# Attention scores built wholly in 32x32 TensorE tiles, and the last residual added by TensorE, in an eight-core two-layer decoder

### What does this kernel compute?

```python
Q, K, V = split_heads(q @ w_q.T + b_q), split_heads(k @ w_k.T + b_k), split_heads(v @ w_v.T + b_v)
scores = jnp.einsum('bhqd,bhkd->bhqk', Q, K) / np.sqrt(HD)      # HD = 8, NH = 16
scores = jnp.where(mask == 0, jnp.float32(-1e9), scores)
weights = jax.nn.softmax(scores, axis=-1)
out = jnp.einsum('bhqk,bhkd->bhqd', weights, V)
...
# last sublayer
gate, y = fp4_linear(x, w_gate), fp4_linear(x, w_up)
return x + fp4_linear(jax.nn.silu(gate) * y, w_down)
```

### What does the change do?

In `peaks` and `scores` the float32 product of queries and keys, and in `scores` also the bfloat16 product that subtracts the maxima, are cut by output rows: each 32x128 tile becomes four 32x32 tiles, as the mask's products were already. In `down` a product of the identity with `x` opens the bank, the six products of each sequence add to it, and ScalarE copies the sum to `x`; VectorE's addition `down_add` is gone. The order lists of tensor, vector, scalar and gpsimd are new throughout.

```diff
 def peaks(g, b):
...
-                for i, out in enumerate(outs):
-                    at = slice(i * RG, (i + 1) * RG)
-                    pe.matmul(out[:, 0:HPG * LC].rearrange("p (h k) -> p h k", h=HPG), one[at, g, b * L:(b + 1) * L],
-                              k_own[at, :, j * P:j * P + LC], start=False, stop=True,
-                              tile_position=(i * RG, 0)).then_inc(ranked, 1)
+                for c in range(U):
+                    for i, out in enumerate(outs):
+                        at, to = slice(i * RG, (i + 1) * RG), slice(c * RG, (c + 1) * RG)
+                        last = pe.matmul(out[to, 0:HPG * LC].rearrange("p (h k) -> p h k", h=HPG),
+                                         one[at, g, b * L + c * RG:b * L + (c + 1) * RG],
+                                         k_own[at, :, j * P:j * P + LC], start=False, stop=True,
+                                         tile_position=(i * RG, c * RG))
+                        if c == U - 1:
+                            last.then_inc(ranked, 1)
...
 def scores(g, b):
...
-                for i, out in enumerate(outs):
-                    pair = slice(i * RG, i * RG + 2)
-                    pe.matmul(out[:], lift[pair, :], shift_rows[pair, j % ROOMS, :], start=False, stop=False,
-                              tile_position=(i * RG, 0))
-                for i, out in enumerate(outs):
-                    at = slice(i * RG, (i + 1) * RG)
-                    pe.matmul(out[:].rearrange("p (h q) -> p h q", h=HPG), kT[at, j * P:(j + 1) * P],
-                              q_own[at, g % 2, :, b * L:(b + 1) * L], start=False, stop=True,
-                              tile_position=(i * RG, 0)).then_inc(scored, 1)
+                for c in range(U):
+                    for i, out in enumerate(outs):
+                        pair, to = slice(i * RG, i * RG + 2), slice(c * RG, (c + 1) * RG)
+                        pe.matmul(out[to, :], lift[pair, to], shift_rows[pair, j % ROOMS, :], start=False, stop=False,
+                                  tile_position=(i * RG, c * RG))
+                for c in range(U):
+                    for i, out in enumerate(outs):
+                        at, to = slice(i * RG, (i + 1) * RG), slice(c * RG, (c + 1) * RG)
+                        last = pe.matmul(out[to, :].rearrange("p (h q) -> p h q", h=HPG),
+                                         kT[at, j * P + c * RG:j * P + (c + 1) * RG],
+                                         q_own[at, g % 2, :, b * L:(b + 1) * L], start=False, stop=True,
+                                         tile_position=(i * RG, c * RG))
+                        if c == U - 1:
+                            last.then_inc(scored, 1)
...
             def down(g):
                 out = banks.take(pe, "down", g, (x5_ready, g + 1))
+                pe.wait_ge(x4_ready, g + 1)
+                pe.matmul(out[:, 0:W], ident, flat(rows(g)), start=True, stop=False)
                 for b in range(GB):
                     j = GB * g + b
                     pe.wait_ge(hT_ready, j + 1)
                     for f, n in enumerate(KC):
                         last = pe.matmul(out[:, b * P:(b + 1) * P], hT[0:n, j % 2, f, :], dnT[0:n, f, :],
-                                         start=(f == 0), stop=(f == 2))
+                                         start=False, stop=(b == GB - 1 and f == 2))
...
-            def down_add(g):
-                dve.wait_ge(down_made, g + 1)
-                dve.tensor_tensor(rows(g), paired(bank("down", g)), rows(g), ALU.add).then_inc(x5_ready, 1)
...
+            def down_copy(g):
+                act.wait_ge(down_made, g + 1)
+                act.copy(flat(rows(g)), bank("down", g)).then_inc(x5_ready, 1)
```

The end of TensorE's list keeps its shape; from `gates.0` on the places of the stages and their banks differ:

```diff
-        turn_hidden.21@2 down.2@5 turn_hidden.30@0 turn_hidden.31@6 down.3@3""",
+        down.0@1 turn_hidden.10@4 turn_hidden.11@0 turn_hidden.20@2 down.1@6 turn_hidden.21@4 down.2@5
+        turn_hidden.30@0 turn_hidden.31@1 down.3@3""",
```

More of the change, by code:

```diff
@@ L65 @@
         taps_sum@0 taps_spectrum@1 spectra.0@2 spectra.1@3 turn0.0@4 turn0.1@5 inverse.0@6 gates.0@7 gates.1@0
[L66 to L88, removed]
-        turn_hidden.21@2 down.2@5 turn_hidden.30@0 turn_hidden.31@6 down.3@3""",
+        inverse.1@1 mixes.0@2 mixes.1@4 keys.0@5 finals.0@3 keys.1@7 turn0.2@6 finals.1@0 spectra.2@1 gates.2@2
@@ new lines @@
+        rank_product@4 pen_move@3 pen_turn@6 any_rows@5 turn1.0@0 spectra.3@7 queries.0@1 inverse.2@4
+        peaks.00@5063 peaks.01@1247 mixes.2@5 inverse.3@0 turn1.1@6 turn0.3@5 mixes.3@3 queries.1@1 finals.2@0
+        gates.3@6 peaks.10@2541 peaks.11@0367 turn_shifts.0@2 values.0@5 values.1@2 values.2@4 turn1.2@1
+        values.3@5 finals.3@2 queries.2@0 scores.00@1345 peaks.20@6702 turn_shifts.1@1 weigh.00@3 turn1.3@4
+        peaks.21@6570 scores.01@2134 queries.3@6 kv_rows.0@5 turn_raw.00@7 scores.10@2013 peaks.30@4675
@@ new lines @@
+        weigh.01@2 turn_shifts.2@0 scores.11@4136 peaks.31@2075 weigh.10@4 turn_on.00@1 turn_raw.01@3
+        kv_rows.1@2 turn_raw.10@6 scores.20@0475 scores.21@3621 turn_shifts.3@0 turn_on.01@4 weigh.11@7
+        weigh.20@5 project.0@0 turn_on.10@4 turn_raw.11@3 turn_raw.20@6 scores.30@7504 scores.31@2361 weigh.21@7
+        weigh.30@5 turn_on.11@0 kv_sums.0@4 turn_raw.21@7 turn_raw.30@2 turn2.0@3 turn_on.20@5 project.1@0
+        turn_on.21@6 weigh.31@7 turn_on.30@1 project.2@4 turn_raw.31@0 ffn_hidden.0@3256 turn_on.31@7
@@ new lines @@
+        turn_weight.0@4 turn2.1@0 project.3@3 ffn_hidden.1@2170 turn_weight.1@5 lows.0@3 lows.1@6 turn2.2@2
+        ffn_out.0@4 ffn_out.1@1 turn2.3@7 ffn_hidden.2@0362 ffn_hidden.3@4710 lows.2@3 turn3.0@6 turn3.1@2
+        kv_sums.1@4 features.0@7 ffn_out.2@6 features.1@3 lows.3@2 energies.0@1 ffn_out.3@0 feature_rows.0@4
+        feature_rows.1@6 energies.1@7 turn_e.0@3 kv_rows.2@2 turn3.2@0 self_out.0@1 turn_e.1@4 features.2@3
+        turn_weight.2@6 turn3.3@7 self_out.1@0 feature_rows.2@1 features.3@4 energies.2@3 energies.3@7 turn4.0@0
@@ new lines @@
+        turn_e.2@2 lin_queries.0@4 self_out.2@5 feature_rows.3@3 kv_rows.3@1 turn_e.3@0 turn_weight.3@2
+        turn4.1@7 numerators.0@4 lin_queries.1@5 self_out.3@7 turn_weight.4@0 turn_weight.5@3 lin_out.0@5
+        turn_weight.6@7 turn4.2@4 kv_sums.2@1 lin_queries.2@6 numerators.1@2 numerators.2@4 lin_out.1@1
+        turn4.3@0 turn_weight.7@3 kv_sums.3@7 lin_queries.3@6 turn_weight.8@5 lin_out.2@2 numerators.3@0
+        lin_out.3@4 turn5.0@6 gate_up.00@71 gate_up.01@20 turn5.1@3 gate_up.10@56 gate_up.11@41 turn5.2@3
@@ L90 @@
+        gate_up.20@07 gate_up.21@61 turn_hidden.00@3 turn_hidden.01@2 turn5.3@7 gate_up.30@31 gate_up.31@75
+        down.0@1 turn_hidden.10@4 turn_hidden.11@0 turn_hidden.20@2 down.1@6 turn_hidden.21@4 down.2@5
+        turn_hidden.30@0 turn_hidden.31@1 down.3@3""",
     "vector": """
         value_clears.4 value_clears.5 value_clears.6 phases.0 phases.1 exponents phases.2 phases.3 phases.4
-        phases.5 phases.6 phases.7 stats0.0 state_weights moments0.0 oscillations guard0.0 shift0.0 stats0.1
+        phases.5 stats0.0 phases.6 phases.7 moments0.0 state_weights guard0.0 oscillations shift0.0 stats0.1
@@ L93 @@
         moments0.1 guard0.1 shift0.1 products.0 y_cos.0 products.1 y_cos.1 stats0.2 stats0.3 moments0.2
[L94 to L127, removed]
@@ L128 @@
-        down_add.0 down_add.1 down_add.2 down_add.3""",
+        moments0.3 split_biases.0 guard0.2 masks.0 gating.0 guard0.3 split_biases.1 shift0.2 masks.1 gating.1
+        masks.2 add0.0 shift0.3 masks.3 stats1.0 masks.4 moments1.0 w_peaks.0 w_peaks.1 guard1.0 add0.1
+        w_scales.0 products.2 shift1.0 stats1.1 value_clears.7 moments1.1 w_inverses.0 y_cos.2 any_copy
+        penT_copy pen_copy guard1.1 query_bias.0 products.3 shift1.1 w_scales.1 y_cos.3 w_inverses.1 peak.000
+        peak.001 peak.002 peak.003 peak.010 gating.2 peak.011 peak.012 query_bias.1 add0.2 peak.013 stats1.2
@@ new lines @@
+        shifts.0 moments1.2 shift_rests.0 guard1.2 peak.100 peak.101 shift1.2 peak.102 peak.103 gating.3
+        peak.110 peak.111 peak.112 peak.113 query_bias.2 add0.3 stats1.3 moments1.3 guard1.3 shifts.1
+        shift_rests.1 w_peaks.2 peak.200 shift1.3 peak.201 peak.202 peak.203 w_adding.0 peak.210 peak.211
+        peak.212 peak.213 shifts.2 w_taking.0 invert_sums.00 query_bias.3 query_own.20 normalize.00 query_own.21
+        key_features.0 w_scales.2 query_own.22 query_own.23 shift_rests.2 w_inverses.2 peak.300 peak.301
@@ new lines @@
+        peak.302 peak.303 w_adding.1 peak.310 peak.311 peak.312 peak.313 shifts.3 query_own.30 invert_sums.01
+        invert_sums.10 normalize.01 normalize.10 w_adding.2 shift_rests.3 query_own.31 query_own.32 query_own.33
+        add1.0 invert_sums.11 w_taking.1 invert_sums.20 normalize.11 normalize.20 key_features.1 w_taking.2
+        stats2.0 moments2.0 guard2.0 apply2.0 invert_sums.21 invert_sums.30 normalize.21 add1.1 normalize.30
```

(86 more changed lines are left out.)

### What did one profiled run look like?

One profiled execution on the slowest core, in us unless ns is written; L12 is line 12 of the kernel. 1 busy time (PEld: TensorE's weight loads), 2 busy tenths in 40 slices (PEclk: granted clock), 3 DMA queues, 4 the chain that ended last, 5 costly groups with the idle time before them and its releaser, 6 DMA issues.

```text
span 159.7 us, 3693 instructions; the slowest of 8 cores (157.8 to 159.7 us)
## 1 busy us (share of the span) xinstructions
PE 134.0 (84%) x1263; PEld 90.8 (57%) x1263; DVE 123.9 (78%) x428; ACT 112.5 (70%) x295; POOL 60.0 (38%) x98
## 2 busy tenths in 40 slices
PE   0298999999889999999999999997693488588883
PEld 0177574657245454748868777786572354355762
DVE  5749899999879984375558265679979999979791
ACT  3646799957986729978986999999727385636450
POOL 6117434830302500042147111422335457764900
PEclk9999999999999999999999999999879659879998
DMA  3998000000000000000000000000000000000003
GB/s 78 215 333 295 18 4 2 2 4 2 2 6 2 4 4 6 7 1 4 0 0 4 2 0 0 4 2 0 0 0 0 0 0 4 2 0 0 2 0 131
DMA packets 2738, 4.56 MB, mean 29 GB/s; under 512 B 736, under 2 KB 1920, under 8 KB 2720
## 3 DMA queue, kind: packets, MB, share of 16 engines
q1 hardware_dynamic: 2720, 4.33, 9.1%
HBM read 3.74 MB, written 0.52 MB: 27 GB/s over the span
## 4 chain that ended last, share of the span: by engine, by line
PE 41%; DVE 31%; ACT 16%; issue 5%; POOL 3%; DMA 1%; DVEq 0%
PE bank L674 5%; PE bank L659 4%; DVE n_st L252 3%; DVE nm L1027 3%; PE bank L719 3%; PE bank L837 3%; PE bank L857 3%; PE bank L627 3%; ACT xn L278 2%; ACT wide L1328 2%; DVE wide L1100 2%; ACT probs L1306 2%; PE bank L502 2%; ACT wide L1339 2%; PE bank L649 2%
## 5 line engine op out<-in xcount | busy, mean ns | idle before, releaser
L268 POOL TENSOR_TENSOR n_rs<-n_ve,neg_half 128x2 f32<-128x2 f32 x28 | 20.2, 725 | 62.6 <-DVE n_ve L263 50.3
L278 ACT ACTIVATE xn<-x,n_nb,n_rs 128x128 f32<-128x128 f32 x40 | 17.5, 491 | 5.7 <-DVE n_nb L272 5.6
L1306 ACT ACTIVATE probs<-bank 120x512 f32<-120x512 f32 x32 | 17.0, 606 | 6.0 <-PE bank L659 5.0
L1027 DVE TENSOR_REDUCE nm<-bank 128x4 f32<-128x480 f32 x32 | 19.2, 647 | 1.6 <-PE bank L627 1.6
L837 PE MATMUL bank<-guT,xT 128*128 128x352 f32 x32 | 13.8, 588 | 4.2 <-ACT xT L1231 4.2
L1231 ACT COPY xT<-bank 128x256 f32<-128x256 f32 x24 | 8.8, 374 | 7.5 <-PE bank L485 7.4
L837 PEld LDWEIGHTS bank<-guT,xT 128*128 128x128 f32 x32 | 7.5, 247 | 9.2 <-issue 5.6
L252 DVE BATCH_NORM_STATS2 n_st<-x 128x6 f32<-128x128 f32 x48 | 11.2, 276 | 0.3
L971 DVE TENSOR_TENSOR x<-bank,x 128x256 f32<-128x256 f32 x12 | 5.0, 420 | 8.1 <-PE bank L700 5.4
L1465 POOL TENSOR_TENSOR x<-x,all_rows 128x256 f32<-128x256 f32 x12 | 8.6, 744 | 1.3 <-ACT xn L278 1.3
L627 PE MATMUL bank<-k_own,one 32*128 32x480 f32 x64 | 8.7, 613 | 0.0
(11 more groups left out here) (217 smaller groups left out, 373.9 us busy)
## 6 DMA issues: line engine op xcount, KB each, us to landing
...
```

The costliest lines, as they stand in the source:

```text
L268: pool.tensor_tensor(self.rs[:, g, :], self.ve[:, g, :], self.half[:], ALU.pow).then_inc(self.rstd_ready, 1)
L278: last = act.activation(out[:, b, :], x[:, b, :], ACT.Identity, bias=self.nb[:, g, b:b + 1], scale=self.rs[:, g, b:b + 1])
L1027: dve.tensor_reduce(nm[:, g, b, HPG * i:HPG * (i + 1)], banks.of["peak", u][:, 0:HPG * LC].rearrange("p (h k) -> p h k", h=HPG), AX.X, ALU ...
L1306: act.activation(probs[:, j % 2, 4 * i:4 * i + 4, :].rearrange("p h q -> p (h q)"), banks.of["score", u][0:LC, :], ACT.Exp, scale=float(HD ...
```

### What were the times without the change?

| | us |
|---|---|
| median of 2 runs | 161.66 (161.57 to 161.76) |
| profiled execution, its own time | 161.51 |
| span of the slowest core in it (core 5) | 159.7 |
| spans of all cores | 157.8 to 159.7 |
| busy: PE, PEld, DVE | 134.0 (84%), 90.8 (57%), 123.9 (78%) |
| busy: ACT, POOL | 112.5 (70%), 60.0 (38%) |
| shares of the chain that ended last: PE, DVE, ACT, issue | 41%, 31%, 16%, 5% |

### What happened to the run time?

The edit saved 1.2% of the run time.

| | before | after |
|---|---|---|
| median of 2 runs, us | 161.66 (161.57 to 161.76) | 159.62 (159.56 to 159.67) |
| ratio, 95% interval | | 0.9879 (0.9858 to 0.9900) |
| profiled execution, spans of the cores | 157.8 to 159.7 | 156.0 to 157.9 |
| PE, DVE, ACT busy | 134.0, 123.9, 112.5 | 132.9, 121.0, 113.7 |
| instructions | 3693 | 4669 |

The account below looks back on a forecast made before the run. TensorE was taken to set the pace in most score stages, VectorE being as full from 32 to 44 us. The sum was 161.7 - 1.6 (score stages) + 0.35 (end), new orders neutral: 160.4 us, range 157.8 to 162.6.

Parts of the forecast that it names:

- the 1.6 us that the tiles were to gain: Score stages: 3 us in all, 2.2 where TensorE leads, less a quarter for waits on ACT and DVE, leaving 1.6.
- the 0.35 us that the end was to cost: Last `down`: identity product adds about 0.4 us, ScalarE's copy is hardly shorter than the addition; end moves out by 0.35.
- the 1.3 us that the forecast promised in all: Whole kernel: 1.6 us gained in score stages less 0.35 at the end, from 161.7 to 160.4 us.
- The new orders taken as neutral: Order lists of the whole kernel: counted as neither gain nor loss in the net sum.
- VectorE was as full as TensorE from 32 to 44 us: From 32 to 44 us: DVE busy 11.3 of 12 us, so a shorter `peaks` there mostly waits for it.
- About 0.2 us gained in each of 16 score stages: `scores` from 1.55 to 0.17 + 0.17 + 1.02 = 1.36 us, `peaks` from 1.36 to 0.17 + 1.02 = 1.19.
- the 1.02 us of the product with the values: In `weigh`, 32 small float32 entries take 1.02 us; assumed for the 32 float32 entries of each score stage.
- 0.17 us, a term for which it named no row: In `scores`: one of two 0.17 us terms in the estimate 0.17 + 0.17 + 1.02 = 1.36 us.
- The change of the tile's shape: Score stages: wide products begin only as the mask's group nears its end; one shape lets tiles go on while neighbours finish.
- That small float32 tiles of one row group might not run together: Score stages, strongest counter-case: each grows 0.35 us, kernel about 166 us; slower by over 2% was given 0.08.

### Why the prediction's number held and its reasons did not

The forecast was 160.4 us (157.8 to 162.6), and 159.62 was measured: direction and range hold. The cause it gave is wrong, and that the number came near is luck: the 1.6 us that the tiles were to gain were not there, the 0.35 us that the end was to cost are not shown, and the new orders, put at nothing, gained more than the 1.3 us that the forecast promised in all.

**Main cause: the new order lists, above all VectorE's in the opening of the attention.** With the new lists alone, and the score tiles and the last addition as before, the kernel took 158.7 us, ratio 0.9851 (0.9796 to 0.9906); with the tiles alone it took 162.1 us, ratio 1.0042. From the first row-maximum stage to the first product with the values, core 3 took 18.71 us before and 16.76 after, and behind it next to nothing was gained: to the first FFN product 32.92 and 32.86 us, and from there to the end of the core 79.8 and 79.9. VectorE was busy 17.91 of the 18.71 us. The old list had it round a weight for the last sublayer there (two items of 0.69 us), stand 0.58 us waiting for GpSimd's power ahead of the maxima's remainder that TensorE's next transpose needs, and clear a buffer (0.48 us). The new list does these elsewhere. Putting these four items back into the kernel with new lists took its fastest core from 155.6 back to 157.5 us (157.8 before) and the ratio to 0.9977 (0.9937 to 1.0017): the gain was gone, with TensorE's list untouched. Not all of it was undone in place: of the 0.98 us that the new lists alone had gained between the first and the third row-maximum stage 0.78 stayed, where the new TensorE list does the 1.09 us of one inverse transform ahead of the first stage instead of behind it; and from the first product with the values to the first FFN product the items cost 0.62 us, more than the 0.33 that the new lists alone had gained there.

Point by point:

- "The new orders taken as neutral." This is the step that failed. They alone were worth -2.4 us (the ratio 0.9851, of 161.3). The forecast had seen that VectorE was as full as TensorE from 32 to 44 us, but read it only as a reason why shorter TensorE stages would not pay, and not as the place where another VectorE list would.
- "About 0.2 us gained in each of 16 score stages, 1.6 in all." The start of one stage to the start of the next did fall, from 1.55 to 1.30 us in `scores` (the products in front of the exponentials) and from 1.36 to between 1.02 and 1.12 in `peaks` (those in front of the row maxima). But that is the front of a stage only. Under the new orders a pair of `scores` stages took 3.25 us in small tiles and 3.10 in wide ones, a pair of `peaks` 2.67 and 2.73, and the stretch that holds all 16 stages 49.62 us in small tiles and 49.42 in wide ones: no gain. The float32 products, 32 entries for 8, last 1.34 us for 1.03; what the tiles save at the change of shape they lose there. The estimate took for these 32 entries the 1.02 us of the product with the values, whose entries have 128 columns each; the score products have 512. For the 16 small bfloat16 products it had 0.17 us, a term for which it named no row; the next products start 0.22 us behind them.
- The change of the tile's shape does cost something, as the forecast said: with only the middle product of `scores` wide and the others small, a pair took 3.59 us, and the kernel 161.9 us. A stage with small, wide and small products is the worst of the three.
- "At the end the change costs 0.35 us." The identity product stood in the chain with 0.43 us as forecast, yet with VectorE's addition back the kernel took 159.3 us against 159.6, inside the intervals, and the fastest core 155.9 against 156.0: no cost is shown. With VectorE adding, one earlier addition stood in the chain with 0.34 us, which the forecast left out; it took the last group of sequences alone.
- That small float32 tiles of one row group might not run together: they do, but not for free, as the 1.34 us show. Four times the instructions took 1.3 times as long.

What stays open: of the new lists' 2.2 us up to the first FFN product (51.63 against 49.47), the four items gave back 1.75 (to 51.22); the rest is in other moves, and TensorE's share was not tried by itself. Two partial edits of the old lists did not bring the gain, so these moves don't suffice from the old side. With the two roundings and the item that waits for GpSimd moved later, the kernel took 161.6 us: behind the next maxima they met two more of their kind ahead of the next transpose, and what the first stretch won (0.57 us) the next lost (1.05 us). With TensorE's inverse transform moved ahead as well it took 162.8 us.
